# Edge attention stage: accumulators brought out bank by bank, and a run of messages weighed and summed in four portions

## The chip, the cores and the metric

The kernel runs on one core of one Trainium2 chip, as one program. The metric is the device time in microseconds; it is given as the median of three runs, and the profile is of one execution of its own. The core has five engines with queues of their own: TensorE (PE), VectorE (DVE), ScalarE (ACT), GpSimd (POOL) and SyncE (SP). They meet only at semaphores, which one engine raises and another waits for.

## The reference

A graph network in two layers over 6250 nodes and 100000 edges, sorted by target. The change touches the edges of the second, an attention layer in which every edge stands in both directions. Cut to what matters:

```python
src_vec = concat([node_feature[node_i], stf])            # 128 + 64 columns
tgt_vec = concat([node_feature[node_j], ef, et])         # 128 + 64 + 64
q = relu(src_vec @ Wq + bq).reshape(-1, 2, 64)
k = relu(tgt_vec @ Wk + bk).reshape(-1, 2, 64)
v = (tgt_vec @ Wv + bv).reshape(-1, 2, 64)
att = sum(q * k, axis=-1) * SCALE
e = exp(att - segment_max(att, node_i)[node_i])
scores = e / segment_sum(e, node_i)[node_i]
out_emb = segment_sum(scores[:, :, None] * v, node_i)    # 6250 x 128
```

## The kernel before, in words

The node parts of q, k and v are computed once per node, in the table `tn` (386 columns). `l1_edges_ordered` then does the edges: 196 groups of 512 edges (GE), each as 4 chunks (CG) of 128 edges on the partitions. A pass of the loop body (`i`) does R = 4 groups (`p`), so there are T = 49 passes. Per group:

- SyncE (lines 1602 to 1619) loads the indices, the target numbers, the edge features `ft` and `fe`, and a window `win` of 128 rows of `tn`, since the targets of a group lie close together.
- GpSimd (`gather`, line 1632) issues four indirect DMAs that fetch the other end's rows of `tn` into `rows`. Behind the gather of group n it issues the four scatters of group n-3 (`scatter`, line 1639), which write the messages of the source side to `msg_s`.
- TensorE (`body`, from line 1702) forms the products of the edge features (lines 1709, 1712) in `ps`, of which there are two, of three accumulator banks each (4 chunks x 384 columns). Then `join` (line 1697) adds the target's rows to the group before, by a product of the window with the 0/1 matrix `pick`. Its order is: products of n, join of n-1, products of n+1. The products of n wait until `ps` of group n-2 is out (`tv_ok`).
- VectorE (`body`, from line 1793) builds `pick`, adds `rows` to the products for one direction (`fs`, line 1809, and the values `msg[1]`, line 1811) once the products of the group and its gathered rows are there, and in `finish` (from line 1781) multiplies q and k of the group before and sums them into scores. The join of a group waits for the sums of line 1811 (`sv_ok`).
- ScalarE (`body`, from line 1859) waits for the join, brings q and k with a relu into `ftr` (two passes, line 1869) and the values into `msg[0]` (line 1874), which also frees `ps`, and stores the messages of the group before.

Behind the groups runs the softmax of the target side, by blocks of 128 target nodes, one block per pass and three passes late (LATE). Its messages lie in a row in `shared`, and a run of up to 32 messages (RUN) per node comes with one indirect DMA into one of two buffers `run` (line 1645, `fetch`). The steps: VectorE writes the address (`aim`, line 1728, in the third group of a pass, two passes late); GpSimd issues the fetch at the end of the pass; in the next pass VectorE computes scores and maximum in the first group (`run_scores`, from line 1730); ScalarE takes the exponentials (`run_weights`, line 1847, ahead of its second group) and multiplies the run by the weights, 64 passes of 64 columns (`run_weigh`, line 1855) in the second, third and fourth group; VectorE sums the run over its 32 slots in one reduction of 4096 elements per partition (`run_sum`, line 1776) in the first group of the pass after, ahead of `run_scores`. The last blocks are done behind the loop by VectorE alone (`run_weigh`, line 1767).

All orders are written out by hand in these bodies, and each engine takes its instructions strictly in that order.

## Time and profile before

| | us |
|---|---|
| median of three runs | 4584.89 (4579.14 to 4642.22) |
| profiled execution, its own time | 4585.18 |
| its span, first to last instruction | 4583.5 |
| mean granted clock of TensorE | 0.811 of full |
| busy in the span | PE 3669.7, DVE 3184.0, ACT 2090.6, POOL 2529.0 |

The profile is of one execution. A time at the start of a row counts from the start of the span. "Busy" is the time in which an engine works on an instruction; for GpSimd's DMAs that is the writing of the descriptors, not the transfer. PEclk is the clock granted to TensorE, as a share of its full speed. In a wait, the name to the right of the arrow is what came last.

### The profile page before, as it was taken

The page shows a single profiled execution, that of the slowest core. Times are in us where ns is not written, and L with a number is a line of the kernel's source. Part 1 is how long each engine was busy: PE and PEld are TensorE (multiplying, and loading weights), DVE is VectorE, ACT ScalarE, POOL GpSimd, SP SyncE. Part 2 cuts the span into 40 slices and gives each one's busy share as a digit, 9 for nine tenths or more (in the row PEclk, how much of TensorE's full clock was granted, in tenths as well). Part 3 has the DMA queues.
Part 4 walks back from the last instruction along what each step waited for, and adds up shares of the span by engine and source line. Part 5 has one row for each costly group of instructions (what it writes and reads, how often), then busy time and mean ns, then how long its engine had stood idle before and what let it go on. Part 6 is the DMA issues. An engine that isn't in the chain of part 4 may idle for free. (4 is left out here: it accounts for less than half of the span.)

```text
span 4583.5 us, 76007 instructions
## 1 busy us (share of the span) xinstructions
PE 3669.7 (80%) x15511; PEld 2500.2 (55%) x15511; DVE 3184.0 (69%) x7621; ACT 2090.6 (46%) x5506; POOL 2529.0 (55%) x2708
## 2 busy tenths in 40 slices
PE   4787787776979995688878888888888888829995
PEld 2566566564459993455555555555555555514443
DVE  4777777776867775356666666666666676679996
ACT  1666666665734443124445545454444545520001
POOL 2777777774011113676667777777777777731110
PEclk8878778787989997777777877777777777769997
DMA  6777777775834443677777777777777777748772
GB/s 162 193 191 190 194 189 192 193 193 182 323 119 131 130 130 117 178 230 227 217 224 228 240 224 240 223 241 228 232 241 222 242 223 238 234 137 333 302 305 86
DMA packets 538298, 953.73 MB, mean 208 GB/s; under 512 B 132321, under 2 KB 336354, under 8 KB 525154
## 3 DMA queue, kind: packets, MB, share of 16 engines
q0 software_dynamic: 115040, 475.92, 32.8%
q1 hardware_dynamic: 344738, 362.52, 28.4%
q10 hardware_dynamic: 78464, 114.72, 6.9%
q14 instruction: 42, 0.34, 0.0%
q8 instruction: 14, 0.23, 0.0%
HBM read 772.44 MB, written 180.39 MB: 208 GB/s over the span
## 5 line engine op out<-in xcount | busy, mean ns | idle before, releaser
L687 POOL DMA_INDIRECT firsto_gs<-ta,firsto_idx x784 | 768.7, 980 | 308.7 <-issue 221.6
L1639 POOL DMA_INDIRECT msg_s<-edgeso_msg,edgeso_to x784 | 768.2, 980 | 284.6 <-issue 229.6
L1632 POOL DMA_INDIRECT edgeso_rows<-tn,edgeso_idx x784 | 754.1, 962 | 247.0 <-issue 236.2
L1709 PE MATMUL edgeso_ps<-edgeso_wt,edgeso_ft 64*128 64x128 f32 x1568 | 474.5, 391 | 355.2 <-ACT edgeso_msg L1874 336.7
L1697 PE MATMUL edgeso_ps<-edgeso_win,edgeso_pick 128*128 128x384 f32 (+2 forms) x2352 | 697.4, 458 | 57.3 <-DVE edgeso_msg L1811 57.3
L1712 PE MATMUL edgeso_ps<-edgeso_we,edgeso_fe 128*128 128x256 f32 (+1 forms) x1960 | 742.6, 491 | 0.0
L1855 ACT ACTIVATE edgeso_run<-edgeso_run,edgeso_weight 128x64 f32<-128x64 f32 x2944 | 716.7, 345 | 0.0
L1709 PEld LDWEIGHTS edgeso_ps<-edgeso_wt,edgeso_ft 64*128 64x128 f32 x1568 | 294.7, 234 | 683.8 <-issue 565.4
L1869 ACT ACTIVATE edgeso_ftr<-edgeso_ps 128x512 f32<-128x512 f32 x392 | 210.0, 579 | 983.1 <-PE edgeso_ps L1697 983.1
L1697 PEld LDWEIGHTS edgeso_ps<-edgeso_win,edgeso_pick 128*128 128x128 f32 x2352 | 496.4, 242 | 221.6 <-issue 144.9
L1776 DVE TENSOR_REDUCE edgeso_part<-edgeso_run 128x128 f32<-128x4096 f32 x49 | 383.1, 7818 | 121.7 <-issue 61.5
L1785 DVE SCALAR_TENSOR_TENSOR edgeso_prod<-edgeso_fs,edgeso_ftr 128x1024 f32<-128x1024 f32 x196 | 239.1, 1220 | 326.9 <-ACT edgeso_msg L1874 326.8
L727 PEld LDWEIGHTS firsto_ps<-ident,firsto_gs 128*128 128x128 f32 x1568 | 264.1, 248 | 357.5 <-DMA firsto_gs<-ta,firsto_idx 315.2
L1712 PEld LDWEIGHTS edgeso_ps<-edgeso_we,edgeso_fe 128*128 128x128 f32 x1960 | 373.7, 250 | 129.1 <-issue 75.0
L727 PE MATMUL firsto_ps<-ident,firsto_gs 128*128 128x128 f32 x1568 | 288.3, 342 | 177.1 <-DMA firsto_gs<-ta,firsto_idx 176.6
L1809 DVE TENSOR_TENSOR edgeso_fs<-edgeso_ps,edgeso_rows 128x1024 f32<-128x1024 f32 x196 | 239.1, 1220 | 271.7 <-DMA edgeso_rows<-tn,edgeso_idx 150.9
L2225 PE MATMUL softs_ps<-softs_prod,ident 128*128 128x512 f32 x800 | 351.1, 599 | 80.3 <-DVE softs_prod L2198 80.3
L2225 PEld LDWEIGHTS softs_ps<-softs_prod,ident 128*128 128x128 f32 x800 | 149.4, 191 | 281.7 <-issue 172.9
L722 PE MATMUL firsto_ps<-firsto_pick,firsto_win 128*128 128x512 f32 x392 | 283.3, 812 | 0.1
L1788 DVE TENSOR_REDUCE edgeso_msg<-edgeso_prod 128x8 f32<-128x512 f32 x392 | 250.6, 681 | 6.7
L1044 POOL TENSOR_TENSOR thirdo_sums<-thirdo_sums,thirdo_part 128x64 f32 x196 | 60.1, 307 | 344.7 <-ACT thirdo_part L1084 328.5
L403 PE MATMUL firsto_ps_t<-firsto_table,firsto_ohT 128*128 128x50 f32 x1568 | 243.3, 309 | 0.3 <-DVE firsto_table L378 0.2
(262 smaller groups left out, 5817.3 us busy)
## 6 DMA issues: line engine op xcount, KB each, us to landing
shared<-edgeso_msg ACTq DMA_DIRECT2D x196, 260.0 KB
firsto_keyrow<-rowf SPq DMA_DIRECT2D x196, 256.0 KB
shared<-firsto_h ACTq DMA_DIRECT2D x196, 256.0 KB
second_h<-shared SPq DMA_DIRECT2D x98, 512.0 KB, 4.8
thirdo_h<-shared SPq DMA_DIRECT2D x196, 256.0 KB, 2.6
edgeso_fe<-in_fe SPq DMA_DIRECT2D x196, 256.0 KB
edgeso_win<-tn SPq DMA_DIRECT2D x196, 192.0 KB
firsto_target<-rowf SPq DMA_DIRECT2D x196, 128.0 KB
```

The lines of the kernel that those rows point to most:

```text
L687: g.indirect_dma_start(gs[k][:, c, :], None, d.ta, bass.IndirectOffsetOnAxis(ap=idx[k][:, c:c + 1], axis=0)).then_inc(got[k], 16)
L722: nc.tensor.matmul(ps[p][:, :], win[k][:, :], pick[p][:, :], start=True, stop=False, skip_group_check=True)
L727: last = nc.tensor.matmul(ps[p][:, c * P:(c + 1) * P], gs[k][:, c, :], m.ident[:, :], start=False, stop=True, skip_group_check=True)
L1632: g.indirect_dma_start(rows[p][:, c, :], None, d.tn, bass.IndirectOffsetOnAxis(ap=idx[p][:, c:c + 1], axis=0)).then_inc(got[p], 16)
L1639: g.indirect_dma_start(d.msg_of[0], bass.IndirectOffsetOnAxis(ap=to[p][:, c:c + 1], axis=0), msg[0][p][:, c, :], None).then_inc(put[p], 16)
L1697: last = nc.tensor.matmul(ps[p % 2][:, c, a * D:b * D], pick[p][:, c * P:(c + 1) * P], win[p][:, a * D:b * D], start=False, stop=True, ski ...
L1709: nc.tensor.matmul(ps[p % 2][:, c, 0:D], ft[p][:, c * P:(c + 1) * P], wt[:, :], start=opens(c, 0), stop=False, skip_group_check=True)
L1712: last = nc.tensor.matmul(ps[p % 2][:, c, a * D:b * D], fe[p][:, c * P:(c + 1) * P], we[:, (a - 1) * D:(b - 1) * D], start=opens(c, a), st ...
L1776: step(v, nc.vector.tensor_reduce(part[:, :], run[q][:, :, 0:D].rearrange("p s f -> p f s"), X, ALU.add), part_ok, n)
L1788: nc.vector.tensor_reduce(msg[w][p][:, :, D:MSG_W], prod[:, :, w * D:(w + 1) * D].rearrange("p c (h f) -> p c h f", h=HEADS), X, ALU.add). ...
L1855: last = nc.scalar.activation(values, values, ACT.Copy, scale=weight[:, s, h:h + 1])
L2225: last = nc.tensor.matmul(ps[p], m.ident[:, :], prod[k % 2][:, c * TOP_UP:(c + 1) * TOP_UP, :], start=c == 0, stop=c == steps - 1)
```

## The change

ScalarE takes a group out of the accumulators in three steps, one for each bank (`bring`), each with two relus and one copy that cover what of q, k and v lies in that bank. TensorE signals the join once per bank, and its products wait for each bank of their own (`free`). The weighing of a run is spread over all four groups of a pass, 8 slots of 32 in each (ScalarE), and the exponentials move from ahead of the second group to behind the first. VectorE sums the run in four portions: those of the first three in the second, third and fourth group, the last in the first group of the next pass, where a small reduction over the four partial sums follows; this now stands behind `run_scores` instead of ahead of it. ScalarE waits with new weights until the old run is weighed. GpSimd and SyncE keep their order; only the counts that they wait for change.

```diff
+    PIECES = R
+    SLICE = RUN // PIECES
+    BANKS = CG * 3 * D // BANK
...
-                            hold(sp, joined, n - R, passed_sp)
+                            hold(sp, joined, (n - R) * BANKS, passed_sp)
...
-                        hold(g, part_ok, i - FETCH - 1, passed)
+                        hold(g, piece_ok, (i - FETCH - 1) * PIECES, passed)
...
+                def bank(c, part):
+                    return (c * 3 + part) // per_bank
+                def free(p, n, c, part, fresh):
+                    if opens(c, part) and not fresh:
+                        pe.wait_ge(tv_ok, (n - 2) * BANKS - (BANKS - 1 - bank(c, part)))
...
-                    last.then_inc(joined, 1)
+                            if (c * 3 + b) % per_bank == 0:
+                                last.then_inc(joined, 1)
...
+                        fresh = first(i) and p < 2
                         pe.wait_ge(f_in[p], i * 48 + 48)
-                        if not (first(i) and p < 2):
-                            pe.wait_ge(tv_ok, n - 2)
+                            free(p, n, c, 0, fresh)
...
+                                free(p, n, c, a, fresh)
...
+                def run_piece(q, k):
+                    nc.vector.tensor_reduce(parts[:, k, :],
+                                            run[q][:, k * SLICE:(k + 1) * SLICE, 0:D].rearrange("p s f -> p f s"), X,
+                                            ALU.add).then_inc(piece_ok, 1)
+                def run_sum(b, n):
+                    v.wait_ge(piece_ok, n * PIECES)
+                    step(v, nc.vector.tensor_reduce(part[:, :], parts[:, :, :].rearrange("p s f -> p f s"), X,
+                                                    ALU.add), part_ok, n)
                     v.wait_ge(old_ok, n)
-                    step(v, nc.vector.tensor_reduce(part[:, :], run[q][:, :, 0:D].rearrange("p s f -> p f s"), X,
-                                                    ALU.add), part_ok, n)
                     step(v, nc.vector.tensor_tensor(m.agg[:, ds(b, 1), :].rearrange("p a f -> p (a f)"), old[:, :],
                                                     part[:, :], ALU.add), block_ok, n)
...
-                            run_sum(i - SUM, i - SUM + 1, q)
                         if behind and p == 0:
                             run_scores(b, nb, 1 - q, pair * 16 if q else pair * 16 - 16)
+                        if p == 0 and not (isinstance(i, int) and i < SUM):
+                            v.wait_ge(weighed, (nb - 1) * PIECES)
+                            run_piece(q, PIECES - 1)
+                            run_sum(b - 1, nb - 1)
                         if behind and p == 1:
                             run_denominator(b, nb)
+                        if behind and p > 0:
+                            v.wait_ge(weighed, nb * PIECES - PIECES + p)
+                            run_piece(1 - q, p - 1)
                         if p == 2 and not (isinstance(i, int) and i < FETCH):
                             aim(i - FETCH, q)
...
+                    for k in range(PIECES):
+                        run_piece(b % 2, k)
+                    run_sum(b, b + 1)
...
+                    if not (isinstance(n, int) and n == 1):
+                        act.wait_ge(weighed, done)
...
-                    if slots[-1] == RUN - 1:
-                        last.then_inc(weighed, 1)
+                    last.then_inc(weighed, 1)
+                def bring(p, n, bank):
+                    part = ps[p % 2].rearrange("p c (t f) -> p (c t) f", t=3)
+                    turned = ftr.rearrange("p c (t f) -> p (c t) f", t=2)
+                    values = msg[0][p][:, :, 0:D]
+                    relus, copies = (
+                        ((((1, 3), (0, 3)), ((0, 0), (1, 1))), (0, 0, 2)),
+                        ((((2, 4), (4, 7)), ((5, 5), (6, 6))), (1, 1, 5)),
+                        ((((7, 7), (9, 9)), ((6, 6), (10, 10))), (2, 3, 8)))[bank]
+                    for (to_a, to_b), (a, b) in relus:
+                        nc.scalar.activation(turned[:, to_a:to_b + 1:2, :], part[:, a:b + 1:3, :], ACT.Relu)
+                    c_a, c_b, a = copies
+                    nc.scalar.activation(values[:, c_a:c_b + 1, :], part[:, a:a + 3 * (c_b - c_a) + 1:3, :], ACT.Copy
+                                         ).then_inc(tv_ok, 1)
                 def body(i, q, pair):
                     behind = not (isinstance(i, int) and i < LATE)
                     for p in range(R):
                         n = i * R + p + 1
-                        if p == 1 and behind:
-                            run_weights(i - LATE + 1)
-                        act.wait_ge(joined, n)
                         if not (first(i) and p == 0):
                             act.wait_ge(prod_ok, n - 1)
-                        for half in range(2):
-                            nc.scalar.activation(ftr[:, :, half * D:(half + 1) * D],
-                                                 ps[p % 2][:, :, (1 - half) * D:(2 - half) * D],
-                                                 ACT.Relu)
                         if not first(i):
                             act.wait_ge(put[p], i * GOT)
-                        nc.scalar.activation(msg[0][p][:, :, 0:D], ps[p % 2][:, :, 2 * D:3 * D], ACT.Copy
-                                             ).then_inc(tv_ok, 1)
+                        for bank in range(BANKS):
+                            act.wait_ge(joined, n * BANKS - (BANKS - 1 - bank))
+                            bring(p, n, bank)
                         if not (first(i) and p == 0):
                             store(i, (p - 1) % R, n - 1)
-                        if behind and p > 0:
-                            run_weigh(i - LATE + 1, 1 - q, range((p - 1) * RUN // 3, p * RUN // 3))
+                        if behind and p == 0:
+                            run_weights(i - LATE + 1, (i - LATE) * PIECES)
+                        if behind:
+                            run_weigh(i - LATE + 1, 1 - q, range(p * SLICE, (p + 1) * SLICE))
```

On ScalarE, in the loop's body, from the store at the end of the first group's part to the end of the second's. Before (line 1847 and 1848 are the exponentials, 1869 and 1874 the passes out of the accumulators, 1855 the weighing):

```order
L1842 DMA shared<-edgeso_msg 128x520
L1846 ISA
L1847 ACTIVATE edgeso_corr<-edgeso_fall 128x2
L1848 ACTIVATE edgeso_weight<-edgeso_under 128x64
L1865 REGISTER_ALU
L1869 ACTIVATE edgeso_ftr<-edgeso_ps 128x4x128 x2
L1874 ACTIVATE edgeso_msg<-edgeso_ps 128x4x128
L1841 REGISTER_ALU
L1842 ISA
L1842 DMA shared<-edgeso_msg 128x520
L1855 ACTIVATE edgeso_run<-edgeso_run,edgeso_weight 128x64 x20
```

Now, the same place, from the second half of bank 1 of the first group to its weighing (line 1902 the relus, 1904 the copy of a bank, 1875 and 1878 the exponentials, 1885 the weighing):

```order
L1902 ACTIVATE edgeso_ftr<-edgeso_ps 128x128
L1904 ACTIVATE edgeso_msg<-edgeso_ps 128x128
L1902 ACTIVATE edgeso_ftr<-edgeso_ps 128x128 x2
L1904 ACTIVATE edgeso_msg<-edgeso_ps 128x2x128
L1869 REGISTER_ALU
L1870 ISA
L1870 DMA shared<-edgeso_msg 128x520
L1874 ISA
L1875 ACTIVATE edgeso_corr<-edgeso_fall 128x2
L1877 REGISTER_ALU
L1878 ACTIVATE edgeso_weight<-edgeso_under 128x64
L1885 ACTIVATE edgeso_run<-edgeso_run,edgeso_weight 128x64 x16
```

Three passes of 4x128 columns became nine of 128 or 2x128, the weighing of 16 passes now stands ahead of the second group's first bank, and the exponentials stand ahead of it.

On VectorE, in the first group of a pass. Before (line 1788 ends `finish`, 1776 is the sum of a run, 1733 to 1743 are the scores):

```order
L1788 TENSOR_REDUCE edgeso_msg<-edgeso_prod 128x4x2 x2
L1791 REGISTER_ALU
L1774 REGISTER_ALU
L1776 TENSOR_REDUCE edgeso_part<-edgeso_run 128x128
L1778 ISA
L1778 TENSOR_TENSOR agg<-edgeso_old,edgeso_part 128x128
L1733 ISA
L1733 TENSOR_SCALAR edgeso_off<-iota_row,deg 128x32
L67 REGISTER_ALU
L1735 ISA
L1736 TENSOR_TENSOR edgeso_score<-edgeso_run,edgeso_off 128x64
L1739 TENSOR_REDUCE edgeso_most<-edgeso_score 128x2
```

Now, the same place (line 1749 to 1756 are the scores, 1788 the last portion, 1794 the sum of the four):

```order
L1749 TENSOR_TENSOR edgeso_score<-edgeso_run,edgeso_off 128x64
L1752 TENSOR_REDUCE edgeso_most<-edgeso_score 128x2
L1754 ISA
L1754 TENSOR_TENSOR edgeso_top<-edgeso_most,top 128x2
L1755 TENSOR_TENSOR edgeso_fall<-top,edgeso_top 128x2
L1756 TENSOR_TENSOR edgeso_under<-edgeso_score,edgeso_top 128x64
L1839 REGISTER_ALU
L1788 TENSOR_REDUCE edgeso_parts<-edgeso_run 128x128
L1794 TENSOR_REDUCE edgeso_part<-edgeso_parts 128x128
L1797 ISA
L1797 TENSOR_TENSOR agg<-edgeso_old,edgeso_part 128x128
```

The reduction over the whole run is gone from ahead of the scores, and a portion with the small sum stands behind them.

On VectorE, in the third group, up to the address of the next fetch. Before (line 1728 is the address):

```order
L1788 TENSOR_REDUCE edgeso_msg<-edgeso_prod 128x4x2 x2
L1791 REGISTER_ALU
L1728 ISA
L1728 TENSOR_SCALAR edgeso_at<-edgeso_at_f 128x1
L1802 ISA
L1802 TENSOR_SCALAR edgeso_pick<-edgeso_target,window 128x512
```

Now (line 1788 is the second portion, 1741 the address):

```order
L1807 TENSOR_REDUCE edgeso_msg<-edgeso_prod 128x4x2 x2
L1810 REGISTER_ALU
L1845 REGISTER_ALU
L1788 TENSOR_REDUCE edgeso_parts<-edgeso_run 128x128
L1741 REGISTER_ALU
L1741 TENSOR_SCALAR edgeso_at<-edgeso_at_f 128x1
L1821 ISA
L1821 TENSOR_SCALAR edgeso_pick<-edgeso_target,window 128x512
```

One portion now stands ahead of the address.

## Rows read from the trace of the kernel before

**Rows 1.** Busy time by stretches: first stage, then edge stage (start and steady part).

```profile
core 0: us, PE busy (x) PEld busy (x) DVE busy (x) ACT busy (x) POOL busy (x), PEclk, DMA share, GB/s
345.00:460.00 115.00, 89.33 (x492) 69.31 (x492) 86.31 (x357) 75.77 (x134) 87.87 (x90) 0.81 0.71 190
1866.00:2055.00 189.00, 157.95 (x513) 103.04 (x513) 82.62 (x129) 41.97 (x115) 132.72 (x137) 0.75 0.75 219
2427.00:4022.00 1595.00, 1306.19 (x4328) 852.93 (x4328) 1056.20 (x1512) 786.69 (x2808) 1149.92 (x1185) 0.77 0.76 233
```

**Rows 2.** Waits in the edge stage, 1900 to 4050: total us, times, longest.

```profile
PE edgeso_ps L1709 <- ACT edgeso_msg L1874: 334.9, 193, 1.8
DVE edgeso_fs L1809 <- DMA edgeso_rows<-tn,edgeso_idx: 142.0, 36, 5.8
POOL edgeso_run L1645 <- DVE edgeso_at L1728: 104.5, 45, 3.4
PE edgeso_ps L1697 <- DVE edgeso_msg L1811: 57.3, 28, 2.9
POOL msg_s L1639 <- DVE edgeso_msg L1788: 44.3, 43, 5.5
```

**Rows 3.** Groups in the edge stage: count | busy us, mean ns | idle before.

```profile
L1639 POOL DMA_INDIRECT msg_s<-edgeso_msg,edgeso_to x772 | 756.5, 980 | 271.2 <-issue 226.9 <-DVE edgeso_msg L1788 44.3
L1632 POOL DMA_INDIRECT edgeso_rows<-tn,edgeso_idx x767 | 737.7, 962 | 233.8 <-issue 231.6 <-DVE edgeso_msg L1788 2.1
L1776 DVE TENSOR_REDUCE edgeso_part<-edgeso_run 128x128 f32<-128x4096 f32 x45 | 351.8, 7818 | 119.2 <-issue 61.5 <-ACT edgeso_run L1855 57.6
L1788 DVE TENSOR_REDUCE edgeso_msg<-edgeso_prod 128x8 f32<-128x512 f32 x386 | 246.8, 681 | 6.6
L1869 ACT ACTIVATE edgeso_ftr<-edgeso_ps 128x512 f32<-128x512 f32 x388 | 207.8, 580 | 950.1 <-PE edgeso_ps L1697 950.1
L1848 ACT ACTIVATE edgeso_weight<-edgeso_under 128x64 f32<-128x64 f32 x46 | 11.0, 239 | 0.0
```

**Rows 4.** The sum of a run, line 1776: duration ns, first and last start.

```profile
L1776 DVE TENSOR_REDUCE edgeso_part<-edgeso_run x45: 7811/7818/7830, 2055.2 to 4022.5; 128x128 f32<-128x4096 f32 x45
```

**Rows 5.** Timeline of TensorE: start, us, count, [idle before <- releaser].

```profile
3002.81 4.62 PE L1697 MATMUL edgeso_ps<-edgeso_win,edgeso_pick 128*128 128x384 f32 x12
...
3009.18 0.46 PE L1709 MATMUL edgeso_ps<-edgeso_wt,edgeso_ft 64*128 64x128 f32 x2 [1.76 <-ACT edgeso_msg L1874]
...
3015.83 3.25 PE L1697 MATMUL edgeso_ps<-edgeso_win,edgeso_pick 128*128 128x384 f32 x12
3020.84 0.46 PE L1709 MATMUL edgeso_ps<-edgeso_wt,edgeso_ft 64*128 64x128 f32 x2 [1.76 <-ACT edgeso_msg L1874]
...
3024.91 2.76 PE L1697 MATMUL edgeso_ps<-edgeso_win,edgeso_pick 128*128 128x384 f32 x12
3029.34 0.48 PE L1709 MATMUL edgeso_ps<-edgeso_wt,edgeso_ft 64*128 64x128 f32 x2 [1.67 <-ACT edgeso_msg L1874]
```

**Rows 6.** Timeline of ScalarE, the same turn.

```profile
3019.12 0.58 ACT L1869 ACTIVATE edgeso_ftr<-edgeso_ps 128x512 f32<-128x512 f32 x1 [7.82 <-PE edgeso_ps L1697]
...
3020.09 0.60 ACT L1874 ACTIVATE edgeso_msg<-edgeso_ps 128x512 f32<-128x512 f32 x1
3020.57 4.88 ACT L1855 ACTIVATE edgeso_run<-edgeso_run,edgeso_weight 128x64 f32<-128x64 f32 x20
```

**Rows 7.** Granted clock (PEclk) in two short stretches, columns as in rows 1.

```profile
3020.90:3024.90 4.00, 4.00 (x18) 2.69 (x19) 3.04 (x5) 4.00 (x19) 0.75 (x2) 1.00 0.68 196
...
3030.40:3035.80 5.40, 5.40 (x15) 3.69 (x15) 1.98 (x4) 4.11 (x18) 4.00 (x5) 0.51 0.97 358
```

**Rows 8.** Timeline around the address of a fetch, all engines.

```profile
3023.49 0.15 DVE L1728 TENSOR_SCALAR edgeso_at<-edgeso_at_f 128x1 int32 x1
...
3024.48 0.98 POOL L1645 DMA_INDIRECT edgeso_run<-shared,edgeso_at  x1 [3.25 <-DVE edgeso_at L1728]
...
3036.26 1.23 DVE L1809 TENSOR_TENSOR edgeso_fs<-edgeso_ps,edgeso_rows 128x1024 f32<-128x1024 f32 x1 [3.49 <-DMA edgeso_rows<-tn,edgeso_idx]
```

More of the change, by code:

```diff
@@ L1575, in l1_edges_ordered @@
         most, top, fall, corr, wsum, den = (sb(x, [P, HEADS]) for x in ("most", "top", "fall", "corr", "wsum", "den"))
-        part, old = sb("part", [P, D]), sb("old", [P, D])
+        parts, part, old = sb("parts", [P, PIECES, D]), sb("part", [P, D]), sb("old", [P, D])
         ps = [pb(f"ps{p}", [P, CG, 3 * D]) for p in range(2)]
@@ L1827, in _ @@
                 aim(T - FETCH, T % 2)
-                run_sum(T - SUM, T - SUM + 1, T % 2)
+                v.wait_ge(weighed, (T - LATE) * PIECES)
+                run_piece(T % 2, PIECES - 1)
+                run_sum(T - SUM, T - SUM + 1)
                 for b in range(T - LATE, LAST_BLOCK + 1):
```

29 lines of the change are left out of this document (13 added, 16 removed).

## The prediction

> **What bounds the kernel now.** I read four views. First the busy time by stretches [rows 1]: the edge stage runs from about 1866 to 4115 us of the span, and in its steady part (2427 to 4022) TensorE is busy for 1306 of 1595 us, GpSimd 1150, VectorE 1056, ScalarE 787. One engine near its limit is not visible there, since GpSimd's row counts only the descriptor work and not the time between two issues. Second the waits [rows 2]: TensorE stood 334.9 us waiting for ScalarE's last copy out of the accumulators (193 times, 1.8 us at most), and 57.3 us for VectorE's sum. GpSimd, whose queue issues every gather and scatter, waited for others only 104.5 us (the start address of a run) and 44.3 us (messages to scatter). Third the groups of instructions [rows 3], for GpSimd's own work: a gather takes 0.962 us, a scatter 0.980, the fetch of a run 0.985, and 0.30 us stand between two of them (231.6 us ahead of 767 gathers). A block of four groups has 16 gathers, 16 scatters and one fetch: 16 x 1.262 + 16 x 1.280 + 1.285 = 42.0 us; the longer gaps at a loop's turn bring it to 42.2. The first stage of the kernel shows the same number unasked: 90 issues in 115 us [rows 1] are 1.278 us each, or 42.2 for 33. Fourth the period: the sum of a run stands once per block, 45 times from 2055.2 to 4022.5 [rows 4], which is 44.7 us a block.
>
> So TensorE sets the pace. Per block it is busy 81.9% of 44.7 = 36.6 us and idle for 4 x 1.76 = 7.0 us behind ScalarE and about 1.2 (57.3 us over 48 blocks) behind VectorE: 44.8, the period to 0.1 us. GpSimd follows close behind with 42.2 us of work and 2.5 of waiting. The timeline shows one turn [rows 5, 6]: the join (12 matmuls) ends at about 3019.1, ScalarE starts at 3019.12, makes three passes of 512 columns 0.48 us apart (the third at 3020.09), and TensorE starts the next group at 3020.84, 1.76 us after it stopped.
>
> **Part 1: bank by bank.** ScalarE now makes nine shorter passes per group, three for each bank, and may start on a bank as soon as its part of the join is done; TensorE waits for each bank alone. No row has a pass over 128 or 256 columns. From 64 columns (239 ns) and 512 (579 ns) [rows 3] a straight line gives 288 and 385 ns, and passes overlap by 0.1 us (0.58 long, 0.48 apart), so 0.19 + 0.19 + 0.28 = 0.67 us for a bank and 2.0 for a group. Bounds: 1.44 us for a group if shortness costs nothing, and 2.9 if each costs as much on top of its columns as a weighing pass. Those are of 64 columns and 0.244 us apart (20 in 4.88 [rows 6]); at the line's 0.76 ns a column 0.195 of it is fixed, and 9 x 0.195 + 1536 x 0.00076 = 2.9. I take 2.0, the line between measured lengths. The join takes 2.76 us at the full clock [rows 5], a third of its columns for each bank, so bank 0 is free about 1.0 + 0.67 = 1.7 us after the join's start, before the join ends. The next group starts on bank 0 at once, and gets to bank 2 only after more than 2 us of matmuls, by when bank 2 (0.7 us behind the join) is out. What hides it is the rest of the join and the first products; if ScalarE is still weighing, its four-portion stint of 16 x 0.244 = 3.9 us can hold bank 0. At the full clock a group of TensorE's takes 4.07 + 2.76 = 6.83 us against 2.0 + 3.9 = 5.9 of ScalarE, so it fits, with 0.9 to spare. I price the stall at zero after, which takes 7.0 us from TensorE's block. Its need is then 36.6 + 1.2 = 37.8 us at today's mix of clocks, below GpSimd's 42.2. What is late next is GpSimd, and the gain is not 7.0 but 44.7 - 42.2 = 2.5 us.
>
> **Part 2: TensorE's clock.** The granted clock is 1.00 in one stretch and 0.51 in another 6 us later [rows 7]; these are the two levels, 2.4 and 1.2 GHz. At the lower one a group takes 6.65 + 4.62 = 11.3 us [rows 5], 45.1 a block, at the full one 27.3. The mean is 0.77 [rows 1]. The fall to 0.51 comes right behind the gap that ends at 3029.34 [rows 5], the rise after a stretch without one. With the gaps gone, TensorE at first has more full clock; but when GpSimd sets the pace it must idle elsewhere, so I expect no higher mean clock, and I need none: 42.2 us allow a mean of 27.3 / 42.2 = 0.65.
> The Trainium skill (TensorE: Matmul & The Clock Gate, HAM oscillation) says that idle gaps bring the clock down and unbroken work keeps it up. By that rule TensorE alone would fall to 27.3 us a block, and by today's rows to 37.8; the sum is the same by both, but the rule raises the chance that TensorE is off the path, and its other half, that waiting for a supply makes the clock swing on every turn, is rival B.
>
> **Part 3: weighing and sum in four portions.** ScalarE's weighing is 64 passes as before, now 16 in each group instead of none, 20, 22 and 22. VectorE's single reduction of 7.82 us becomes four over a quarter each and a last one over 4 x 128. A quarter keeps the step through memory: (7.82 - 0.15) / 4 + 0.15 = 2.07 us; if it ran as densely as the reduction of 512 elements in 0.68 us [rows 3] it would be 1.2. The last one is between 0.68 and 1.1. VectorE's block goes from 66.2% of 44.7 = 29.6 us to between 27.3 and 31.2; I take 31.2. That is far from 42.2, so the addition of 1.6 us costs nothing. The move matters more: the 7.82 us no longer stand ahead of the scores and of the next two groups' sums, which is where TensorE's 57.3 us came from. New waits: VectorE waits in groups 1, 2 and 3 for the portion weighed in the group before. ScalarE needs 3.9 us for it (4.4 in group 0, with the two exponentials), VectorE spends 2.5 us on the products and their sums meanwhile, so at most 1.4 to 1.9 us are waited. Behind that waiting instruction stand the address for the next fetch and the next group's additions, for which GpSimd and TensorE wait.
>
> **The ring through the address.** The address of a fetch is written behind the second portion. From it I count to the next: the fetch goes out 1.0 us later and the first rows of the next four groups are used at 3036.26, 12.8 us after the address at 3023.49 [rows 8]; then additions 1.9, join 2.8 to 4.6, products of a further group 4.1 to 6.7, join 2.8 to 4.6, bank out 0.7, products and sums 2.5, a portion 2.1 with a wait of up to 1.9: 29.7 to 37.8 us. That is under 42.2, so the ring does not set the pace and GpSimd's wait for the address goes away.
>
> **The sum.** The profiled execution took 4585.18 us, its span 4583.5; the median is 4584.89, so no correction is needed.
> - 44 periods of the steady part: 44 x 2.5 = 110 us less (1967.3 against 44 x 42.2 = 1856.8).
> - The first four blocks, 1866 to 2055, have 47 us each. GpSimd needs 42.2, TensorE at the lower clock 45.1; I take 2.5 us each, 10 us less.
> - The tail: the last sum inside the loop's data shrinks by 4.7 us (three portions are done), three blocks behind it grow by 1.6 each. Zero.
> - Not every wait of GpSimd goes: at the turn of the loop and where the clock has just fallen I leave 0.3 us a block, 14 us.
> 4585 - 110 - 10 + 14 = 4479 us, the forecast. With every wait gone it is 4465, and with the first blocks at 42.2 too and nothing lost at the turns, 4450.
>
> **Rivals.**
> A, the forecast: GpSimd's issues set the pace, 42.2 to 43.0 us a block; 4450 to 4505 us. Chance 0.62.
> B, the clock takes the gain back: TensorE idles while it waits for rows, its clock falls behind each such gap, and the mean sinks towards 0.65, at which it is again as slow as GpSimd; jitter of both adds up. For it: the clock falls now behind gaps of 1.76 us, and the new ones would be 42.2 - 27.3 = 15 us a block at the full clock. Against it: a slow clock fills the gap that caused it. At 43.9 us a block the time is 4585 - 45 x 0.8 = 4549 us. Chance 0.17.
> C, the coupling of portions: VectorE waits 1.4 to 1.9 us three times a block and the address comes that much later than I count; or bank 0 waits for ScalarE's 3.9 us. The 7 us saved on TensorE turn into waits of 5 and more; 44.3 us a block, 4567 us. Against it: VectorE has 11 us a block to spare. Chance 0.12.
> D, slower: TensorE stays at the lower level through the whole stage, because short waits by bank come oftener than the single one did. Place: every group of the stage; price: 45.1 us of work and today's 1.2 behind VectorE, 46.3, so 44 x 1.6 = 70 us more, 4655 us. It decides if the mean clock falls under 27.3 / 43.5 = 0.63. Chance 0.06.
> E, it does not do what it says: passes of 128 columns cost as much as those of 512 (9 x 0.48 = 4.3 us), so ScalarE needs 4.3 + 3.9 = 8.2 us per group, more than TensorE's 6.83, and the stall returns in fast groups as 1.4 us instead of 1.76: about 44 us a block, 4554. Chance 0.03.
>
> **How the numbers follow.** The time is A's. About 2% is what can be told from no change here, 4493 us. A lies mostly below it, and I give 0.60 to faster by over 2%; B, C, E and A's upper end give 0.35 to within 2%; D with worse couplings 0.05 to slower. The low end is A with nothing lost, 4450. The high end takes in B and half of C, 4560, which leaves out some 0.15.
>
> **What would show it.** Right: the wait of TensorE for ScalarE falls from 335 us to under 50; GpSimd's waits for VectorE fall from 149 to under 40; the first portion comes back every 42.2 to 43 us; a gather and a scatter still take 0.96 and 0.98 us; ScalarE's passes are near 0.29 and 0.39 us; the portion is near 2.07. TensorE's new idle time stands behind VectorE's sum of gathered rows. Wrong: a mean clock under 0.65 with TensorE hardly idle (B, D); GpSimd still waiting for the address by 2 us a block (C); ScalarE without idle time in a fast group (E).

## The result

| | kernel before | changed kernel |
|---|---|---|
| median, us | 4590.02 (4579.14 to 4642.22, 4 runs) | 4459.61 (4455.13 to 4461.31, 4 runs) |
| ratio to before, 95% interval | | 0.969 (0.962 to 0.977) |
| profiled execution: time, span, mean clock | 4585.18, 4583.5, 0.811 | 4458.1, 4456.4, 0.848 |

The ratio of the runs is 0.969, 3.1% faster; the medians differ by 130.4 us (2.8%) and the two profiled executions by 127.1 us. The forecast was 4479 us, a gain of 106 from the 4585 us known then; the measured time is 19 us below it. GpSimd's issues are the floor, as forecast. The gain came out larger, the last term of the sum and the first blocks were mis-sized, and TensorE's clock did what the forecast had not expected. They are taken one by one below.

The busy time by stretches, in the changed kernel (columns as in [rows 1]; the edge stage now ends near 3989 us, so its steady part is read to 3900):

```profile
core 0: us, PE busy (x) PEld busy (x) DVE busy (x) ACT busy (x) POOL busy (x), PEclk, DMA share, GB/s
1866.00:2055.00 189.00, 151.93 (x568) 97.67 (x568) 99.52 (x155) 61.46 (x255) 136.84 (x141) 0.83 0.80 231
2427.00:3900.00 1473.00, 1104.82 (x4186) 706.68 (x4186) 1041.99 (x1602) 850.98 (x3561) 1122.56 (x1151) 0.85 0.81 244
```

TensorE was busy for 82% of the steady part before and is busy for 75% now, at a granted clock of 0.85 instead of 0.77. GpSimd issues 1151 DMAs in 1473 us, one every 1.280 us, where [rows 1] have 1185 in 1595, one every 1.346. Its 1122.6 us of work and 0.30 us ahead of each issue (345 us) are 1468 us: its queue is full. The waits in the edge stage of the changed kernel, 1900 to 3920 (total us, times, longest):

```profile
PE edgeso_ps L1708 <- DVE edgeso_msg L1830: 495.8, 167, 9.9
DVE edgeso_fs L1828 <- DMA edgeso_rows<-tn,edgeso_idx: 437.3, 53, 10.4
...
PEld edgeso_ps L1721 <- ACT edgeso_msg L1904: 117.3, 192, 1.1
...
POOL edgeso_run L1648 <- issue: 14.0, 46, 0.3
POOL msg_s L1642 <- DVE edgeso_msg L1807: 6.7, 22, 0.3
PE edgeso_ps L1721 <- ACT edgeso_msg L1904: 0.3, 1, 0.3
```

Against [rows 2], TensorE's wait for ScalarE fell from 334.9 us to 0.3 (its weight loads, PEld, still show 117.3 us behind ScalarE, beside matmuls that were running). What it waits for is VectorE's additions, and VectorE waits for gathered rows: the two large numbers are for the most part one wait, handed on from GpSimd. GpSimd's own wait for the address, 104.5 us, is gone: the fetch follows its predecessor after 0.3 us in 46 of 46 cases ("issue" is no wait for anybody).

The costs of the parts, by groups in the steady part (count | busy, mean ns | idle before):

```profile
L1642 POOL DMA_INDIRECT msg_s<-edgeso_msg,edgeso_to x556 | 549.6, 989 | 169.4 <-issue 160.2 <-DVE edgeso_msg L1807 5.5 <-DMA shared<-edgeso_msg 1.5
L1635 POOL DMA_INDIRECT edgeso_rows<-tn,edgeso_idx x560 | 538.9, 962 | 170.7 <-issue 167.6 <-DMA shared<-edgeso_msg 1.5 <-DVE edgeso_msg L1807 1.5
L1788 DVE TENSOR_REDUCE edgeso_parts<-edgeso_run 128x128 f32<-128x1024 f32 x140 | 279.4, 1996 | 8.9
L1902 ACT ACTIVATE edgeso_ftr<-edgeso_ps 128x128 f32<-128x128 f32 x556 | 131.7, 259 | 39.7 <-PE edgeso_ps L1708 26.0
L1902 ACT ACTIVATE edgeso_ftr<-edgeso_ps 128x256 f32<-128x256 f32 x278 | 102.3, 368 | 572.3 <-PE edgeso_ps L1708 563.0 <-DVE edgeso_prod L1804 1.2
```

A gather and a scatter cost what they did (0.962 and 0.989 us against 0.962 and 0.980 in [rows 3]). A portion costs 2.00 us. The reduction over four portions costs 1.03. The period is read from that last reduction, once per block, with its first and last start (1900 to 3920):

```profile
L1794 DVE TENSOR_REDUCE edgeso_part<-edgeso_parts x45: 1025/1034/1045, 2045.8 to 3905.6; 128x128 f32<-128x512 f32 x45
```

(3905.6 - 2045.8) / 44 = 42.27 us a block, against 44.71 in [rows 4]. A turn on TensorE (timeline: start, us, count, [idle before <- releaser]), with its one long gap:

```profile
3012.70 4.30 PE L1708 MATMUL edgeso_ps<-edgeso_win,edgeso_pick 128*128 128x384 f32 x12 [6.19 <-DVE edgeso_msg L1830]
3016.92 0.49 PE L1721 MATMUL edgeso_ps<-edgeso_wt,edgeso_ft 64*128 64x128 f32 x2
...
3023.01 4.26 PE L1708 MATMUL edgeso_ps<-edgeso_win,edgeso_pick 128*128 128x384 f32 x12 [1.83 <-DVE edgeso_msg L1830]
...
3031.30 2.76 PE L1708 MATMUL edgeso_ps<-edgeso_win,edgeso_pick 128*128 128x384 f32 x12
```

The products of the next group (3016.92) now start with no gap behind the join, where [rows 5] have 1.76 us. The idle time has moved: it stands before the join, in this turn 6.19 us once and 1.83 and 0.66 us in two other groups.

### The profile page after: what moved, and what is told of

Its sections match the earlier page's. It is cut to its first block and busy times, and to the rows that moved or that the text cites. A ratio compares the mean times of both kernels' runs of the same rounds, so it can differ in the third digit from the quotient of the medians.

```text
span 4456.4 us, 78163 instructions
## 1 busy us (share of the span) xinstructions
PE 3436.9 (77%) x15511; PEld 2330.1 (52%) x15511; DVE 3212.5 (72%) x7817; ACT 2212.9 (50%) x6682; POOL 2540.8 (57%) x2708
## 5 line engine op out<-in xcount | busy, mean ns | idle before, releaser
L1708 PE MATMUL edgeso_ps<-edgeso_win,edgeso_pick 128*128 128x384 f32 (+2 forms) x2352 | 730.5, 475 | 501.4 <-DVE edgeso_msg L1830 500.8
L1642 POOL DMA_INDIRECT msg_s<-edgeso_msg,edgeso_to x784 | 776.3, 990 | 244.6 <-issue 227.3
L1708 PEld LDWEIGHTS edgeso_ps<-edgeso_win,edgeso_pick 128*128 128x128 f32 x2352 | 484.9, 244 | 688.7 <-issue 616.1
L1902 ACT ACTIVATE edgeso_ftr<-edgeso_ps 128x128 f32<-128x128 f32 (+1 forms) x1176 | 295.4, 295 | 927.6 <-PE edgeso_ps L1708 895.9
L1725 PE MATMUL edgeso_ps<-edgeso_we,edgeso_fe 128*128 128x256 f32 (+1 forms) x1960 | 554.6, 381 | 0.0
L1721 PE MATMUL edgeso_ps<-edgeso_wt,edgeso_ft 64*128 64x128 f32 x1568 | 385.1, 326 | 20.5 <-DMA edgeso_win<-tn 20.2
L1788 DVE TENSOR_REDUCE edgeso_parts<-edgeso_run 128x128 f32<-128x1024 f32 x196 | 390.1, 1994 | 13.7 <-ACT edgeso_run L1885 2.3
L1721 PEld LDWEIGHTS edgeso_ps<-edgeso_wt,edgeso_ft 64*128 64x128 f32 x1568 | 234.1, 187 | 295.1 <-issue 154.4
L1725 PEld LDWEIGHTS edgeso_ps<-edgeso_we,edgeso_fe 128*128 128x128 f32 x1960 | 279.0, 190 | 95.9 <-issue 2.8
L403 PEld LDWEIGHTS firsto_ps_t<-firsto_table,firsto_ohT 128*128 128x128 f32 x1568 | 244.5, 237 | 0.5 <-DVE firsto_table L378 0.4
```

The source lines that it names most:

```text
L403: last = nc.tensor.matmul(ps_t[p][:, c, :], ohT[p][:, c * P:(c + 1) * P], table[p][:, c, :], start=True, stop=True)
L1642: g.indirect_dma_start(d.msg_of[0], bass.IndirectOffsetOnAxis(ap=to[p][:, c:c + 1], axis=0), msg[0][p][:, c, :], None).then_inc(put[p], 16)
L1708: last = nc.tensor.matmul(ps[p % 2][:, c, a * D:b * D], pick[p][:, c * P:(c + 1) * P], win[p][:, a * D:b * D], start=False, stop=True, ski ...
L1721: nc.tensor.matmul(ps[p % 2][:, c, 0:D], ft[p][:, c * P:(c + 1) * P], wt[:, :], start=opens(c, 0), stop=False, skip_group_check=True)
L1725: last = nc.tensor.matmul(ps[p % 2][:, c, a * D:b * D], fe[p][:, c * P:(c + 1) * P], we[:, (a - 1) * D:(b - 1) * D], start=opens(c, a), st ...
L1788: nc.vector.tensor_reduce(parts[:, k, :], run[q][:, k * SLICE:(k + 1) * SLICE, 0:D].rearrange("p s f -> p f s"), X, ALU.add).then_inc(piec ...
```

## The experiments

Each kernel is the one before or the changed one with the edit shown. "Period" is the distance of the block sums in the steady part of the edge stage, over 44 blocks, as above.

### Each part alone

`e1_banks_only`: the kernel before, with `bring`, `free` and the three signals of the join; weighing and sum untouched.

> The kernel before with the first part of the change alone: ScalarE brings a group out bank by bank; weighing (20, 22 and 22 passes in groups 1 to 3) and the single 7.82 us sum of a run stay where they were. Theory G (the gain is the end of TensorE's wait for ScalarE, and GpSimd's issues are the floor after it): TensorE's 335 us of waiting go, the period is 42.2 to 43.2 us a block and the time 4470 to 4520 us. Theory P (the four portions are needed for most of the gain, since VectorE's whole sum still stands ahead of the next two groups' additions, and ScalarE's 22 passes of 0.244 us, 5.4 us, still hold bank 0): TensorE keeps 57 us or more of waiting behind the sum and GpSimd its 104 us for the address; the period is 43.5 us or more and the time above 4530 us. My chances: G 0.5, P 0.5.

`e2_portions_only`: the changed kernel, with the whole group brought out at once, one signal of the join for it and one wait of TensorE:

```diff
-    BANKS = CG * 3 * D // BANK
+    BANKS = 1
...
+                    for half in range(2):
+                        nc.scalar.activation(ftr[:, :, half * D:(half + 1) * D],
+                                             ps[p % 2][:, :, (1 - half) * D:(2 - half) * D],
+                                             ACT.Relu)
+                    nc.scalar.activation(msg[0][p][:, :, 0:D], ps[p % 2][:, :, 2 * D:3 * D], ACT.Copy
+                                         ).then_inc(tv_ok, 1)
```

> The changed kernel with its first part undone: the whole group is brought out by three passes of 512 columns behind the last matmul of the join, and TensorE waits for all of it; weighing and sum stay in four portions. Theory G: TensorE's stall of 1.76 us a group stays (335 us in all), its block needs 36.6 + 7.0 = 43.6 us, so only the 57 us behind the sum can go: 43.6 us a block, 4535 us, and a GpSimd that still waits some 1.4 us a block. Theory P (portions carry most of the gain): under 43.0 us a block and under 4510 us. My chances: G 0.75, P 0.1, slower than the kernel before, because four times a block ScalarE's 3.9 us of weighing stand in front of the passes that bring out, 0.15.

Measured: banks alone 4463.69 us (4458.06 to 4465.88), ratio 0.973 (0.967 to 0.980); portions alone 4472.63 us (4466.91 to 4485.89), ratio 0.975 (0.968 to 0.982). The periods are 42.17 and 42.38 us. Each part alone gives nearly the whole gain, and the two gains don't add up. Banks alone came out as theory G had it, 6 us below its range. Portions alone went against theory G (4535 us) and inside the bounds of theory P, to which the author gave 0.1; yet TensorE's stall is all there (waits of portions alone, 1900 to 3920):

```profile
PE edgeso_ps L1721 <- ACT edgeso_msg L1892: 333.0, 191, 1.8
POOL edgeso_rows L1635 <- issue: 228.9, 751, 0.3
PE edgeso_ps L1708 <- DVE edgeso_msg L1829: 30.5, 21, 2.8
```

So there is a floor near 42.2 us that either part reaches. The next experiments ask what it is, and how each part gets there.

### The floor: one more gather per group

```diff
+        spare = [sb(f"spare{p}", [P, TN_W]) for p in range(R)]
...
+                    g.indirect_dma_start(spare[p][:, :], None, d.tn, bass.IndirectOffsetOnAxis(
+                        ap=idx[p][:, 0:1], axis=0)).then_inc(got[p], 16)
```

The addition is the same for `e5_after_fifth_gather` (changed kernel) and `e6_before_fifth_gather` (kernel before). The expectations count 192 groups; there are 196, which makes 247 us of the 242.

> The changed kernel with one more gather per group, of rows it has gathered already, into a tile that nobody reads: 192 more issues on GpSimd. Theory G (GpSimd's issue time alone sets the pace of the edge stage after the change): each costs its full 1.262 us, 4 x 1.262 = 5.05 us a block, a period of 47.3 us, and the time grows by 192 x 1.262 = 242 us to about 4702 us. Rival R (the ring from VectorE through the address, or TensorE with its joins, sets 42.3 us, and GpSimd's 42.2 of need beside it is chance that does not matter): also then GpSimd becomes the bound, so the growth alone does not refute R, but R expects GpSimd to have slack first: a growth of clearly less than 242 us, by what it waits now. So: 235 to 250 us G; under 220 R.

> The kernel before with the same additional gather per group. Theory G (TensorE with ScalarE's stall sets 44.7 us, GpSimd has 2.5 us of slack a block): the 5.05 us a block first use up the slack; the period is 47.3 us, 2.6 more than now, and the time grows by about 48 x 2.6 = 125 us to 4715 us, the same time within 20 us as the changed kernel with this gather: under a heavier GpSimd the whole change is worth nothing. Rival (the two engines hinder each other and both needs add up in part): growth of 180 us or more, 4770 us or more, and the change keeps most of its 130 us.

Measured: 4698.98 us (4696.52 to 4699.57), 239.4 more than the changed kernel, and 4703.48 us (4696.81 to 4708.51). The periods are 47.24 and 47.14 us, for 47.3 expected. The block sums of the changed kernel with one more gather:

```profile
L1798 DVE TENSOR_REDUCE edgeso_part<-edgeso_parts x45: 1026/1034/1041, 2063.8 to 4142.2; 128x128 f32<-128x512 f32 x45
```

An issue on GpSimd costs the changed kernel nearly its full time, 4.97 us a block for four of 1.26; the kernel before had 2.5 us of slack first. And with one more gather the change is worth nothing: the two medians differ by 4.5 us. One more gather also moves more bytes, so the transfers could be the floor in place of the issues. Against that: the DMA engines' share is 0.81 in the steady part of the changed kernel and falls to 0.77 with the additional gather, while GpSimd's queue is full in both.

### Under the floor: half the gathers

To see what each part does to the rest, GpSimd's floor was lowered to 31.9 us a block. From the second pass of the loop on, only two of four chunks are gathered, so half the rows are stale, and messages go to consecutive slots. The diff shows the gather and the slots; the counts that other engines wait for change with it.

```diff
-                    for c in range(CG):
+                    for c in range(CG if first(i) else KEPT):
...
-                                                rows[p][:, :, 3 * D], ALU.add)
+                                                none[:, :], ALU.add)
```

> The kernel before with GpSimd's floor lowered: from the second block on only 2 of the 4 chunks of rows of a group are gathered (the other two keep the rows of the first block), and since the slot of a message comes with the gathered row, messages are scattered to consecutive slots instead. The values are others; every other instruction is the same. GpSimd then needs 8 x 1.262 + 16 x 1.280 + 1.285 = 31.9 us a block. Theory G as forecast (TensorE with ScalarE's stall sets 44.7 us): the period stays at 44.0 to 44.7 us, and the time within 1.5% of the kernel before, 4520 to 4590 us. Rival I (two engines that are both near their limit hinder each other; the 44.7 us are the jitter of TensorE's clock over a floor of 42.2): the period falls to 42 us or below and the time to 4460 us or less.

> Bank by bank alone (as in the run of that part alone), with GpSimd's floor lowered to 31.9 us a block in the same way (2 of 4 chunks gathered, consecutive slots). It shows what this part does to the other engines' own pace, which the floor hid. Theory G as forecast: TensorE's stall of 7.0 us a block is gone, its need is 36.6 + 1.2 = 37.8 us: a period of 36 to 39 us and a time of 4190 to 4320 us. Rival: ScalarE's 22 passes and VectorE's whole sum hold it at 40 us or more.

> Four portions alone, with GpSimd's floor lowered to 31.9 us a block in the same way. Theory G as forecast: TensorE keeps its 7.0 us behind ScalarE and 36.6 us of work, 43.6 us a block, which the run of this part alone has already put in doubt (42.4 us). Theory K (the portions take away the long idle stretches behind which the clock fell, and the clock, not the stall, is what that part gives back): the granted clock of the stage rises above the 0.81 of that run, and the period falls to 38 to 41 us, a time of 4280 to 4420 us.

> The changed kernel with GpSimd's floor lowered to 31.9 us a block in the same way. As forecast: TensorE's own need after the change is 37.8 us at the old mix of clocks, and the ring through the address is worth 29.7 to 37.8 us, so the period falls from 42.3 to somewhere between 33 and 38 us; I expect 35 and a time near 4110 us. If the period stays above 41 us, something other than GpSimd's issues (the bandwidth of the transfers, the ring) holds the changed kernel too, and the run with one more gather only hid it.

| | median, us | period, us | period with all gathers |
|---|---|---|---|
| before | 4632.17 (4568.2 to 4642.33) | 45.64 | 44.71 |
| banks alone | 4339.52 (4336.17 to 4344.71) | 40.18 | 42.17 |
| portions alone | 4460.90 (4458.4 to 4464.91) | 41.97 | 42.38 |
| both | 4231.66 (4221.51 to 4243.24) | 37.69 | 42.27 |

The kernel before gains nothing from a lighter GpSimd: on that chip it took 4644.8 us itself (4601.1 to 4666.56). Rival I, hindering engines, had the period at 42 us or below and is out, though the period and the time also lie above the ranges that theory G gave (44.0 to 44.7 us, 4520 to 4590). Without the floor the parts differ clearly: 5.5 us a block for banks, 3.7 for portions, 8.0 for both.

The other three expectations missed in part as well. Banks alone, by fixed sums, were to reach 37.8 us and stayed at 40.18, as their rival had it. TensorE is not the limit there: in 2100 to 3600 it waits 320.5 us for VectorE's additions, and GpSimd waits 267.5 us, 7.4 at most, for VectorE's messages, with the whole sum of 7.82 us still in VectorE's order. That this sum is the reason was not tested. Portions alone beat theory G's 43.6 us and missed theory K's 38 to 41 too. Both parts lie inside the wide bounds of 33 to 38 us, but 35 us and 4110 us were expected and 37.69 and 4231.66 measured. The period of both is read here (block sums, changed kernel with half the gathers):

```profile
L1803 DVE TENSOR_REDUCE edgeso_part<-edgeso_parts x45: 1028/1034/1043, 2026.2 to 3684.4; 128x128 f32<-128x512 f32 x45
```

(3684.4 - 2026.2) / 44 = 37.69. The forecast had 37.8 for TensorE's need and 37.8 for the upper end of the ring through the address, the chain from one fetch's address to the next. Which of the two it is, the waits of that kernel tell (2100 to 3600):

```profile
PE edgeso_ps L1710 <- DVE edgeso_msg L1839: 288.9, 111, 7.7
...
POOL edgeso_run L1650 <- DVE edgeso_at L1750: 184.1, 40, 4.9
```

TensorE is idle for 19% of the stretch, so it is not the limit; GpSimd, which now has time to spare, waits 4.6 us for each of 40 addresses. That points to the ring; the next set tests it.

### The slack of the ring

The changed kernel with all its gathers, and 2 or 4 portions reduced a second time ahead of the address:

```diff
+                            for x in range(2):
+                                nc.vector.tensor_reduce(again[:, x, :], run[1 - q][:, SLICE:2 * SLICE, 0:D].rearrange(
+                                    "p s f -> p f s"), X, ALU.add).then_inc(spent, 1)
                         if p == 2 and not (isinstance(i, int) and i < FETCH):
```

> The changed kernel once more, on the chip of the three runs beside it, as their base. GpSimd-bound, so it should repeat to some 5 us while the kernel before scatters more: 4455 to 4466 us.

> The changed kernel with two portions reduced a second time into a tile that nobody reads, in group 2 just ahead of the address of the next fetch: VectorE has 2 x 2.0 = 4.0 us more work a block, all of it in the ring through the address. Theory G (GpSimd's issues set 42.3 us; with GpSimd lightened the ring showed 37.7, so it has 4.5 us of slack): no more than 0.3 us a block, 4455 to 4475 us. Rival R (the ring sets the pace already): up to 4.0 us a block, 4640 us.

> The same with four portions reduced again, 8.0 us more a block ahead of the address. VectorE's whole work is then 31 + 8 = 39 us a block, still under GpSimd's 42.2, so a growth can come only from the ring. Theory G with 4.5 us of slack: 37.7 + 8.0 = 45.7 us a block, 3.4 more than now, 4460 + 48 x 3.4 = 4620 us, with GpSimd waiting for the address by 3 us a block; it may be less where part of the 8 us lies beside a wait of VectorE for rows. If the time stays under 4480 us, the ring has more slack than I think, and something else held the lightened kernel at 37.7.

Measured: the base again 4461.72 us (4459.24 to 4463.34); with 4 us more 4473.87 (4470.9 to 4478.4), period 42.53; with 8 us more 4623.97 (4620.76 to 4625.58), period 45.82. The base has 42.36 here, so the first 4 us cost 0.2 us a block, and the next 4 cost 3.3. That is what theory G had. GpSimd's wait for the address comes back with them (waits with 8 us more, 1900 to 3900):

```profile
POOL edgeso_run L1649 <- DVE edgeso_at L1742: 162.0, 41, 4.9
```

The ring needs 37.7 to 37.8 us (45.82 - 8.0), and has 4.5 us of slack under GpSimd's 42.2.

### What the portions give: the sum, the idle time and the clock

Portions alone should have left TensorE at 43.6 us, by the forecast's arithmetic, and left it at 41.97. The base is the kernel before with half the gathers; one edit cuts VectorE's sum from 32 slots to 2 (the sums then lack 30 slots) and leaves the weighing in its old place.

```diff
-                    step(v, nc.vector.tensor_reduce(part[:, :], run[q][:, :, 0:D].rearrange("p s f -> p f s"), X,
+                    step(v, nc.vector.tensor_reduce(part[:, :], run[q][:, 0:KEPT, 0:D].rearrange("p s f -> p f s"), X,
```

> The kernel before with GpSimd's floor lowered, as before (2 of 4 chunks gathered, consecutive slots), once more on the chip of the run beside it: 45 to 45.7 us a block at a granted clock of 0.76 in the edge stage.

> The same kernel with VectorE's sum of a run cut from 32 slots to 2 (0.3 us instead of 7.82), nothing else changed: ScalarE's stall of 1.76 us a group stays, the weighing stays in three portions. Forecast's arithmetic (TensorE's time is its work at the old mix of clocks plus its stalls, so only the idle time behind VectorE goes, 54.5 us over 33 blocks): 45.6 - 1.65 = 44.0 us a block at the same clock of 0.76. Theory K (that idle time adds to the stall and is what the clock fell behind; without it the clock is higher too, as with four portions alone, 41.97 us at 0.80): 42 to 42.6 us a block at 0.79 or more.

Measured: the base 4630.28 us (4566.36 to 4647.03), period 45.61; with the short sum 4437.43 us (4436.83 and 4438.03, two runs), period 41.96. Theory K holds (42 to 42.6 us at 0.79 or more), to 0.04 us, and the 44.0 us of the forecast's arithmetic do not. The ratio of the base to the kernel before is 1.004 (0.997 to 1.011). A window of the same kernel as the base, from `f1_before_light`, and TensorE's waits there (the base itself has 3916 matmuls, 1215.7 us busy, 0.76, and waits of 227.3 and 56.9 us):

```profile
2100.00:3600.00 1500.00, 1218.13 (x3932) 790.94 (x3931) 960.43 (x1380) 715.11 (x2553) 803.56 (x822) 0.76 0.65 191
```

```profile
PE edgeso_ps L1711 <- ACT edgeso_msg L1883: 227.4, 131, 1.8
...
PE edgeso_ps L1699 <- DVE edgeso_msg L1820: 54.5, 27, 2.9
```

The same window with the sum cut short:

```profile
2100.00:3600.00 1500.00, 1252.50 (x4290) 824.87 (x4290) 787.41 (x1497) 775.15 (x2782) 874.46 (x892) 0.80 0.72 208
```

and the waits of TensorE in it:

```profile
PE edgeso_ps L1711 <- ACT edgeso_msg L1883: 248.1, 143, 1.8
```

TensorE does 4290 matmuls instead of 3932, in 83.5% of the stretch instead of 81.2%: they got shorter, at a clock of 0.80 instead of 0.76. Portions alone, also with half the gathers, show nearly the same line (4290 matmuls, 1252.46 us, 0.80, the same 248.1 us of stall). In both kernels TensorE has no idle time but the stall: 1252.5 + 248.1 = 1500.6 of 1500. With the whole sum the account is 1218.1 + 227.4 + 54.5 = 1500.0: the waits behind the sum come on top, 1.65 us a block. Taking them away gave 3.65 us a block. The other 2.0 are TensorE's work, the same in count, which went from 37.0 us a block (81.2% of 45.61) to 35.0 (83.5% of 41.96) at the higher clock.

The Trainium skill (TensorE: Matmul & The Clock Gate, A second HAM failure mode: psum-queue depth-cycling) describes short idle spells between groups of matmuls, at the accumulators, that make the clock swing. The traces agree: with the stalls of 1.8 us alone the clock is 0.80, and with waits of up to 2.9 us behind the sum besides it is 0.76. It is not the sum of idle time that decides: with neither kind of wait it is 0.85 in the changed kernel, where TensorE idles more, 25% of the steady part, but in fewer and longer gaps. It falls to 0.80 again in that kernel with one more gather per group, where TensorE waits longer for rows (567.8 us in 2000). Which single gap brings the clock down no run here shows.

### A version that beats both

```diff
-                    for k in range(PIECES):
-                        run_piece(b % 2, k)
-                    run_sum(b, b + 1)
+                    run_halved(b, b + 1, b % 2, b - (T - LATE))
...
+                    for x, wide in enumerate((16, 8, 4, 2)):
+                        step(v, nc.vector.tensor_tensor(run[q][:, 0:wide, 0:D], run[q][:, 0:wide, 0:D],
+                                                        run[q][:, wide:2 * wide, 0:D], ALU.add), halved, k * 4 + x + 1)
```

> An attempt to beat both: the changed kernel, whose four blocks behind the loop are summed by halving (additions of 2048, 1024, 512, 256 and 128 elements per partition, dense along the features) instead of by four reductions and a last one. The four reductions take 7.64 us and the last 1.02 with a stride of one row between elements; a multiplication of 2048 elements in the same place takes 2.28, so 4096 elements in all should take 2.28 + 1.2 + 0.65 + 0.4 + 0.3 = 4.8 us. 3.9 us less in each of four blocks that stand alone on VectorE: 15 us, 4445 us. Rival: the fetch of a block (8.4 us to land) or its release is what the tail waits for, and the gain is 5 us or less.

Measured: 4450.41 us (4444.54 to 4453.48), 11.3 less than the changed kernel on the same chip (4459.24 to 4463.34), and the two sets of four runs don't overlap. That is 0.25%, less than the 15 us expected. The blocks done by VectorE alone are three, not four as the expectation has it, and each went from 16.0 to 12.2 us. In the changed kernel (timeline of VectorE, one such block):

```profile
3961.72 7.64 DVE L1788 TENSOR_REDUCE edgeso_parts<-edgeso_run 128x128 f32<-128x1024 f32 x4
3969.39 1.02 DVE L1794 TENSOR_REDUCE edgeso_part<-edgeso_parts 128x128 f32<-128x512 f32 x1
```

and by halves:

```profile
3962.75 4.74 DVE L1803 TENSOR_TENSOR edgeso_run<-edgeso_run 128x2048 f32<-128x2048 f32 x4
3967.53 0.29 DVE L1806 TENSOR_TENSOR edgeso_part<-edgeso_run 128x128 f32<-128x128 f32 x1
```

5.03 us for 8.66. The Trainium skill (VectorE: DVE Perf Modes, Rules for kernel authors) calls the reduction the slowest of VectorE's operations and advises restructuring on a hot path. The trace agrees as far as these two forms go.

## Why the prediction came out as it did

**What bounds the kernel before.** TensorE with its stalls is right. A lighter GpSimd gave it nothing (4632 us against 4645), and a heavier one cost it only what exceeded 2.5 us a block.

**The floor.** 42.0 to 42.2 us from GpSimd's issues is right, measured 42.27, and shown from above by one more gather (47.24) and from below by half the gathers (37.69, where the ring takes over).

**The steady part.** 110 us by the first term of the sum, 107.4 measured (44 x 2.44). With the last term, 14 us for waits, the forecast had left only 96.

**The step that failed: 14 us for waits of GpSimd that would stay.** They are not there: the period is 0.07 us over the 42.2, 3 us in all. The last term of the sum assumed 0.3 us a block at the loop's turn and where the clock has fallen. The ring has 4.5 us of slack, and what the loop's turn and the moving clock delay in it stays below that; GpSimd's waits for others in the stretch are of 0.3 us each. The forecast had its own two ends of the ring, 29.7 to 37.8 us, and could have concluded that even the upper one leaves 4.4. It named the sum without this term, 4465 us, and that is 5 us from the median.

**The first blocks, the second term mis-sized.** Forecast 10 us, measured 18.4. From the first gather (1866.0 before, 1868.2 after) to the first block sum's addition (2063.1 and 2046.9) there were 197.1 us and are 178.7: 18.4 less. Banks alone have 182.7, portions alone 192.9, so the banks give 14.4 of it. The term took 2.5 us a block, as in the steady part, although it had read 47 us a block there, 4.8 over the floor. That reading was the better guide.

**The tail.** Forecast zero, measured 3.7 us less (85.8 against 82.1 us from the last addition in the loop to the next stage). The last sum in the loop shrank by 4.7 us as forecast, but four portions and their sum take 7.64 + 1.02 = 8.66 us against 7.82, 0.84 more in each of three blocks and not 1.6. That makes 2.2 us; the other 1.5 stays open.

Together: 107.4 + 18.4 + 3.7, less 2.2 us by which the earlier stages ended later, are 127.3 of the 127.1 us.

**Part 1.** A stall of 7.0 us a block to nothing is right (0.3 us in all). The relus of 128 columns took 0.259 us where 0.288 was worked out, those of 256 0.368 for 0.385; the copies took 0.287 and 0.393. Rival E is out. That TensorE's own need is then 37.8 us a block was never seen: with half the gathers banks alone and both parts are held by other engines.

**Part 2, the step with a wrong mechanism.** "I expect no higher mean clock" was wrong: 0.85 for 0.77. The reason given, that TensorE must idle elsewhere when GpSimd sets the pace, is half of it. It does idle, but in the turn above in one long gap and two short ones, instead of four of 1.76 us. The granted clock is 0.65 over the join behind the gap of 6.19 us, 1.00 over the products behind it, 0.65 again over the join behind the gap of 1.83 us, and 1.00 from there to the end of the turn, the gap of 0.66 us included. So the lower level holds for part of two joins in four. As GpSimd set the pace, the error cost the sum nothing; the forecast itself said that a mean of 0.65 would do. It did hide that portions alone would nearly reach the floor: at a fixed mix of clocks they leave 43.6 us, in truth 41.97 with half the gathers. Rivals B and D, both of which let the clock fall, are out.

**Part 3.** A portion took 2.00 us for 2.07. VectorE waits for a weighed portion twice in the whole stage, 2.3 us together, not three times a block. The whole sum's place cost 57 us of TensorE's waiting as read, but the experiment with the short sum gave back 3.65 us a block for 1.65 us of waits. Rival C, that coupled waits eat the gain, is out: 4 us in the ring cost 0.2.

## What to carry to other kernels

When one queue sets a floor close under today's period, price each part of a change against that floor alone: two parts that each reach it are together worth no more than one, and the next gain is in the queue (here GpSimd's 33 issues a block, each 1.26 to 1.28 us). To see what a part does to the other engines, lower the floor in an experiment and measure again. TensorE's time is not its work at a fixed clock plus its stalls: where it was the bound here and its clock moved between the two levels, the idle time removed came back more than twice (3.65 us for 1.65).

## What the runs showed of the hardware

- Removing 1.65 us of idle time a block from a TensorE that keeps stalls of 1.76 us four times a block raised its mean granted clock from 0.76 to 0.80 and saved 3.65 us.
- The kernel before, bound by TensorE at a moving clock, scatters from run to run and between chips: it had medians of 4589, 4635, 4645 and 4583 us beside the experiments, with clocks of 0.803 to 0.820. Bound by GpSimd's issues, the changed kernel gave 4459.6 and 4461.7, all eight runs within 8.2 us. A TensorE bound alone does not make the scatter: portions alone with half the gathers are bound by TensorE too, and their four runs lie within 6.5 us.
- VectorE reduces 4096 elements a row apart in 7.82 us and 1024 in 2.00, 1.9 ns an element in both; adding 2048 pairs along dense rows takes 2.29 us, 1.1 ns for each.
